# Reordering the front of an embedding and bilinear-tower kernel: which engine splits, picks and sums first

## The chip, the cores and the metric
One core of a Trainium2 chip. The metric is the device time of one execution in microseconds, the median of the runs of a kernel. The times of the kernel before: 193.78, 191.56 and 191.67 us.

## The reference, cut to what matters
For each of 2048 samples, 16 rows of embedding tables are looked up by `ids` (16 columns each), combined with the sample's dense features `x0` (39 x 16) in a bilinear form, and the 256 results go through a tower of three layers.

```python
e = stack([tbl_f[ids[:, f]] for f in range(16)], axis=1)            # 2048 x 16 x 16
A = repeat(x0, 16, axis=1);  Bm = repeat(e_as_xl, 39, axis=2)...     # n = 16 * 39 pairs
z = einsum('bnh,bnd,nk,khd,kd->bkh', A, Bm, alpha, w, hv)
h = concatenate([z.reshape(2048, 256), dense_ctx], axis=1)
h = maximum(h @ W_top1 + b_top1, 0); h = maximum(h @ W_top2 + b_top2, 0)
y = h @ W_top3
```
(In the program `e` plays `xl`, and `r_x0` the features. Nine of the tables are small, with 1000 or 1250 rows; seven have 12500 or 125000.)

## The kernel before
**Halves and steps.** The samples are taken in 8 halves of 256 (a half is two tiles of 128). Each half has 5 steps, 40 in all. Step s makes one product on VectorE (`multiply`, line 598): a window of e against an 8-row block of x0, 128 x 2048. TensorE contracts it into z (`contract`, line 841). After 5 steps ScalarE keeps z and TensorE runs the tower: l1, l2, l3 (lines 766, 773, 779, 787).

**Where e comes from.** Rows of the seven larger tables come by indirect DMAs that GpSimd issues (line 438), two tiles each, 14 for a half, in three groups of 6, 2 and 6. Rows of the nine small tables (HOT) are picked by TensorE. An id is split into a row of 125 and a place in it. `group_ids` (lines 501, 503) makes the row numbers from the transposed ids, TensorE broadcasts them over the partitions (an "ids" job of `fill_t`, line 759), ScalarE casts them to ids_b (`empty`, line 627), VectorE compares (`make_plane`, line 453) to one-hot planes, and `pick_rows` (line 806) multiplies these with the table. `make_mask` (lines 511 to 525) makes the mask of places; `keep_rows` (lines 474, 488) masks what was picked and sums it into e. A "fill" or "pick" i is one such group of picks, a keep i the VectorE work on it: 0 to 3 belong to half 0, 4 to 6 to half 1. The table is held as three bf16 parts whose sum is the fp32 value: ScalarE casts a part (`keep_part`, line 674), VectorE subtracts it (`split_off`, line 496), three parts for each of two packs of tables.

**From e to the product.** ScalarE spreads e into e_cols (`spread_e`, line 654), TensorE turns it (`turn_windows(n, j)`, line 829, three turns for a half, j = 0 serves two steps, 1 one and 2 two). `IDLE_TURNS` puts transposes of the identity (line 820) ahead of three turns; their results are overwritten. The matrix m_w for `contract` is made once in the front: alpha in three bf16 parts (lines 554, 557), `sum_ab` (line 850) with constant windows, ab_t kept by ScalarE (`keep_ab`, line 663), `sum_m` (line 864) against v_diag, `cut_m` (line 684).

**What sets the order.** Each engine's program is written out by hand, and semaphores tie them. The front is a straight list for each engine ahead of `for s in range(STEPS)`; inside the loop the tables `PLANE_STEPS`, `PICK_STEPS`, `KEEP_STEPS`, `JOBS` and `CONTRACTS` say which step has which planes, picks, keeps, tower or ids jobs and contracts. Ids of halves 0 to 3 go by TensorE, of later halves by a store to DRAM and a broadcast load by SyncE. SyncE's and ScalarE's queues issue the loads in program order. win_bank[0] to [2], bank 5 and two t_banks hold what TensorE makes. A contract of 8 matmuls shows as 16 records in the trace, since fp32 matmuls have two; a turn of 2 or 4 transposes and a row of 10 idle turns show as many as they are.

## Time and profile before
| what | us |
|---|---|
| median of 3 runs | 191.67 |
| profiled execution | 189.79 |
| its span | 188.0 |
| TensorE busy | 168.2 |
| VectorE busy | 150.8 |
| GpSimd busy | 111.0 |
| ScalarE busy | 63.2 |

The profiled execution has 1.79 us around its span. Shares of busy time mean little by themselves here: TensorE's idle time lies in one part of the span, and what counts is which wait ends last there. In a timeline row the number in brackets is the engine's idle time before the row and what ended it.

### The profile page before, as it was taken

To read this page: it belongs to the slowest core of one execution; us is meant where nothing else is said; L and a number is where in the kernel's file an instruction comes from. 1 tells how busy PE (TensorE), PEld (TensorE's weight loads), DVE (VectorE), ACT (ScalarE), POOL (GpSimd) and SP (SyncE) were. 2 spreads that over 40 slices of the span, in tenths; PEclk is the share of its full clock that TensorE was granted. 3 is DMA by queue.
4 is the path that set the end of the run, shared out by engine and by line. 5 is a ranking of instruction groups with operands and counts; after the bars stand their busy time and mean duration, and the time that the engine had idled before them with its cause. 6 is when DMAs were issued, how large, how long until landed. Compare 5 with 4: busy or idle time off the path is not lost.

```text
span 188.0 us, 5323 instructions
## 1 busy us (share of the span) xinstructions
PE 168.2 (89%) x2238; PEld 127.9 (68%) x2238; DVE 150.8 (80%) x220; ACT 63.2 (34%) x190; POOL 111.0 (59%) x116
## 2 busy tenths in 40 slices
PE   5357596991999979999999999999999999999994
PEld 1156584780769856977787879696968786686682
DVE  3968798579199999499999999999899989777000
ACT  3276628214135113321244034312521242351232
POOL 2877777757427777572778777777777777000000
PEclk9759789997599999999999999999999999999999
DMA  4986956938689988666638892976565661000000
GB/s 70 345 255 99 265 188 200 149 81 197 160 331 305 316 315 201 159 235 229 164 78 300 285 227 68 329 224 215 181 239 138 146 221 18 2 0 3 0 0 4
DMA packets 14448, 32.64 MB, mean 174 GB/s; under 512 B 6435, under 2 KB 10320, under 8 KB 11344
## 3 DMA queue, kind: packets, MB, share of 16 engines
q1 hardware_dynamic: 9717, 29.95, 52.2%
q0 software_dynamic: 3584, 0.92, 5.0%
q10 hardware_dynamic: 1124, 1.43, 2.5%
q8 instruction: 18, 0.29, 0.6%
q14 instruction: 5, 0.04, 0.1%
HBM read 32.25 MB, written 0.05 MB: 172 GB/s over the span
## 4 chain that ended last, share of the span: by engine, by line
PE 78%; DVE 8%; ACT 5%; DMA 3%; issue 2%; SPq 2%; ACTq 0%; DVEq 0%
PE bank L841 18%; PE bank L773 16%; PE bank L806 14%; PE bank L779 14%; PE bank L829 5%; PE bank L766 5%; DMA table<-tbl_dram 3%; DVE e L488 3%; PE bank L864 2%; PE bank L820 2%; DVE masked L474 2%; PE bank L759 2%; ACT e_cols L654 2%; SPq L370 2%; PE bank L787 1%
## 5 line engine op out<-in xcount | busy, mean ns | idle before, releaser
L438 POOL DMA_INDIRECT e<-tbl_dram,ids_all x112 | 110.8, 990 | 48.0 <-issue 32.0
L598 DVE TENSOR_TENSOR prod<-x,bank 128x2048 f32<-128x2048 f32 x40 | 90.3, 2279 | 8.3 <-issue 5.3
L841 PE MATMUL bank<-prod,m_w 128*32 128x256 f32 x640 | 39.4, 387 | 0.0
L806 PEld LDWEIGHTS bank<-parts,onehot 125*128 125x128 bf16 x864 | 31.1, 101 | 5.1 <-issue 2.5
L806 PE MATMUL bank<-parts,onehot 125*128 125x64 bf16 (+1 forms) x864 | 32.3, 200 | 1.3 <-ACT parts L674 1.3
L773 PE MATMUL bank<-tower,w_z 128*128 128x256 f32 x128 | 31.4, 389 | 0.0
L779 PE MATMUL bank<-tower,w 128*128 128x256 f32 x128 | 30.5, 381 | 0.1
L841 PEld LDWEIGHTS bank<-prod,m_w 128*32 128x32 f32 x640 | 19.1, 111 | 14.1 <-issue 4.0
L773 PEld LDWEIGHTS bank<-tower,w_z 128*128 128x128 f32 x128 | 23.1, 190 | 5.2 <-ACT tower L678 2.7
L779 PEld LDWEIGHTS bank<-tower,w 128*128 128x128 f32 x128 | 23.3, 191 | 3.4 <-ACT tower L631 0.5
L488 DVE TENSOR_REDUCE e<-masked 128x32 f32<-128x160 f32 (+4 forms) x61 | 23.5, 434 | 0.9
L654 ACT COPY e_cols<-e 128x128 f32<-128x128 f32 x80 | 18.5, 306 | 11.1 <-DVE e L488 11.1
L631 ACT ACTIVATE tower<-bank,b_w 128x256 f32<-128x256 f32 x32 | 13.4, 470 | 26.0 <-PE bank L773 26.0
L633 ACT ACTIVATE tower<-bank,b_w 128x256 f32<-128x256 f32 x16 | 7.6, 474 | 42.8 <-PE bank L779 42.8
L474 DVE TENSOR_TENSOR masked<-bank,mask 128x320 f32<-128x320 f32 (+6 forms) x50 | 16.1, 362 | 6.5 <-PE bank L806 4.0
L829 PE MATMUL bank<-consts,e_cols 128*128 128x128 f32 x80 | 14.3, 295 | 4.3 <-ACT e_cols L654 4.3
L829 PEld LDWEIGHTS bank<-consts,e_cols 128*128 128x128 f32 x80 | 11.8, 194 | 7.0 <-ACT e_cols L654 3.6
L759 PE MATMUL bank<-ids_half,pick 9*125 9x256 f16 x36 | 7.0, 297 | 10.3 <-ACT ids_b L627 9.0
L627 ACT CAST ids_b<-bank 125x512 f16<-125x512 f32 (+1 forms) x20 | 10.0, 544 | 12.7 <-PE bank L759 12.6
L453 DVE TENSOR_SCALAR onehot<-ids_b,row_of 125x2304 bf16<-125x2304 f16 (+2 forms) x18 | 13.3, 751 | 0.7 <-ACT ids_b L627 0.7
L759 PEld LDWEIGHTS bank<-ids_half,pick 9*125 9x125 f16 x36 | 3.7, 134 | 13.7 <-ACT ids_b L627 10.3
L766 PE MATMUL bank<-ctx_x,ctx_w 16*128 16x256 f32 x64 | 9.1, 400 | 0.0
(48 smaller groups left out, 68.2 us busy)
## 6 DMA issues: line engine op xcount, KB each, us to landing
x<-x_dram SPq DMA_DIRECT2D x16, 1024.0 KB, 6.3
x<-x_dram SPq DMA_DIRECT2D x16, 512.0 KB, 5.9
ids_b<-ids_half_dram SPq DMA_DIRECT2D x4, 576.0 KB, 8.7
e<-tbl_dram,ids_all POOLq DMA_INDIRECT x112, 4.6
prod<-windows_c_dram ACTq DMA_DIRECT2D x1, 768.0 KB, 6.4
prod<-windows_c_dram ACTq DMA_DIRECT2D x1, 512.0 KB, 4.4
w_z<-w_z_dram SPq DMA_DIRECT2D x1, 512.0 KB, 7.5
w<-w_dram SPq DMA_DIRECT2D x1, 512.0 KB, 7.1
```

Of the source, the lines that this page charges most:

```text
L438: nc.gpsimd.indirect_dma_start(out=e[:, tile, f * D:(f + 1) * D], out_offset=None, in_=t[f"tbl_{f}"][:, :], in_offset=bass.IndirectOffsetO ...
L474: made = nc.vector.tensor_tensor(masked[:, i % 2, cols].rearrange("p (f m d) -> p f m d", m=m, d=D), o_bank[i % 2][:, cols].rearrange("p ( ...
L488: made = nc.vector.tensor_reduce(dst, src, AX.X, ALU.add)
L598: nc.vector.tensor_tensor(prod[:, s % NPROD, :].rearrange("p (q b) -> p q b", q=HP), x0[:, tile % NX, :].rearrange("p (q b) -> p q b", q=H ...
L654: made = nc.scalar.copy(dst, src)
L759: made = nc.tensor.matmul(out[0:TP, (f - m) * HB:(f - m + 1) * HB], pick[:, f:f + 1].to_broadcast([len(HOT), TP]), ids_half[:, n * HB:(n + ...
L766: nc.tensor.matmul(t_bank[(at + block) % 2][:, block // 2 * HB:(block // 2 + 1) * HB], ctx_w[rows, block * P:(block + 1) * P], ctx_x[rows, ...
L773: made = nc.tensor.matmul(out[:, i * HB:(i + 1) * HB], w1_z[:, a, w], z_t[:, n % 2, a, :], start=False, stop=a == 1, skip_group_check=True)
L779: made = nc.tensor.matmul(out[:, 0:HB], w2[:, k, m * P:(m + 1) * P], h1[:, k, :], start=k == 0, stop=k == 3)
L806: made = nc.tensor.matmul(o_bank[i % 2][:, at:at + m * D], onehot[:, n % 2, g, HOT.index(f), tile * P:(tile + 1) * P], parts[:, part, KT_A ...
L829: made = nc.tensor.transpose(win_bank[j][:, i * HB + bt * P:i * HB + (bt + 1) * P], src, ident)
L841: made = nc.tensor.matmul(z_bank[q * ZW:(q + 1) * ZW, a * HB:(a + 1) * HB], m_w[:, UNIT_OF[g], hp * ZW:(hp + 1) * ZW], prod[:, s % NPROD, ...
```

## The change
The computation stays as it was. On VectorE the first pack's parts are all made by `split_first` (three casts and two subtractions), ScalarE's `keep_part` keeps to the second pack. Only ids of halves 0 and 1 are cast at the start, those of halves 2, 3 and 4 to 7 behind products 2 and 4. The place mask of half 0 and the first planes stand ahead of the parts, alpha's parts behind. On TensorE the picks 0 and 1 (`pick_first`) stand ahead of the sums of alpha and go part by part; the first turn stands between the first 48 and the other 72 of these sums; the ids jobs of half 1 are spread among the m sums. Picks and keeps of half 1 move one step or so on, ids jobs of halves 2 and 3 from steps 1 to 4 to steps 2 to 4. The idle turns are gone. x0's first tile is loaded ahead of the second pack; the small last rows of the first pack's tables go by ScalarE's queue, and the windows are issued only once the first pack has landed.

```diff
-PLANE_STEPS = {1: [1, 1], 2: [4, 5], 3: [7, 8], ...
-PICK_STEPS = {1: [2, 2, 3], 2: [6, 7, 7], ...
-KEEP_STEPS = {1: [2, 3, 3], 2: [7, 8, 8], ...
+PLANE_STEPS = {1: [2, 2], 2: [5, 5], 3: [7, 8], ...
+PICK_STEPS = {1: [3, 3, 3], 2: [6, 7, 7], ...
+KEEP_STEPS = {1: [3, 4, 4], 2: [7, 8, 8], ...
...
-        JOBS.setdefault(2 * _n - 3 + _j // 5, []).append(("ids", _n, _j))
+        JOBS.setdefault(2 + _j // 5 if _n == 2 else 4, []).append(("ids", _n, _j))
...
-IDLE_TURNS = {(0, 1): 4, (0, 2): 10, (1, 0): 10}
+IDLE_TURNS = {}
...
@@ sync
+            load_x0(0)
             load_table(1)
-            load_x0(0)
...
-            sp.wait_ge(ids_cast, 2)
+            sp.wait_ge(ids_cast, 4)
...
@@ vector
+            def split_first():
+                dve.wait_ge(in_table[0], 16 * len(TABLE_LOADS[0]) * len(PACKS[0]))
+                for n in range(3):
+                    src = table_of(0) if n == 0 else rests[0][n - 1]
+                    if n > 0:
+                        dve.wait_ge(first_left, n)
+                    nc.vector.tensor_copy(parts_of(0, n), src).then_inc(first_split, 1)
+                    if n < 2:
+                        dve.wait_ge(first_split, n + 1)
+                        nc.vector.tensor_tensor(rests[0][n], src, parts_of(0, n), ALU.subtract).then_inc(first_left, 1)
...
-            group_ids(1, HB, B)
+            group_ids(1, HB, 2 * HB)
+            make_mask(0, 0, 2)
+            for g in range(G):
+                make_plane(0, g, 0)
+            split_first()
             for n in range(3):
...
-            split_off(0, 0)
-            make_mask(0, 0, 2)
-            split_off(0, 1)
+            keep_rows(0)
+            keep_rows(1)
+            split_off(0)
             for g in range(G):
                 make_plane(0, g, 1)
...
                 multiply(s)
                 for i in KEEPS.get(s, []):
                     keep_rows(i)
+                if s == 0:
+                    split_off(1)
+                    spread_v()
+                elif s == 1:
+                    make_mask(1, 2, NT)
                     keep_rows(2)
                     keep_rows(3)
+                elif s == 2:
+                    group_ids(2, 2 * HB, 4 * HB)
+                elif s == 4:
+                    group_ids(3, 4 * HB, B)
...
@@ scalar
+            for f in PACKS[0]:
+                act.dma_start(table_rows(f, lo, hi), dram_rows(f, lo, hi)).then_inc(in_table[0], 16)
...
+            keep_part(0)
+            spread_e(0, 0)
+            keep_part(1)
+            for ft in range(2):
                 keep_ab(ft)
+            for job in JOBS[BEFORE][IDS_JOBS:IDS_JOBS + 2]:
+                empty(job)
+            for ft in range(2, FT):
+                keep_ab(ft)
+            keep_part(2)
...
@@ tensor
+            pick_first()
             sum_ab(0)
             sum_ab(1)
+            turn_windows(0, 0)
             for ft in range(2, FT):
                 sum_ab(ft)
+            for job in JOBS[BEFORE][IDS_JOBS:IDS_JOBS + 2]:
+                fill_t(job)
             sum_m(0)
+            fill_t(JOBS[BEFORE][IDS_JOBS + 2])
             pick_rows(2)
             pick_rows(3)
             sum_m(1)
+            fill_t(JOBS[BEFORE][IDS_JOBS + 3])
             sum_m(2)
+            fill_t(JOBS[BEFORE][IDS_JOBS + 4])
```

What stands in a row on TensorE from the first ids broadcasts (L759) to the matmuls of the second turn (L829), before. L850 are alpha's sums, L806 picks, L864 m sums, L820 idle turns:

```order
L759 MATMUL bank<-ids_half,pick 125x256 x9
L850 MATMUL bank<-prod,alpha_p 32x128 x120
L806 MATMUL bank<-parts,onehot 128x80 x18
...
L864 MATMUL bank<-v_diag,tower 128x256 x2
L829 MATMUL bank<-consts,e_cols 128x128 x4
L759 MATMUL bank<-ids_half,pick 125x256 x2
L806 MATMUL bank<-parts,onehot 128x80 x6
...
L864 MATMUL bank<-v_diag,tower 128x256 x4
L759 MATMUL bank<-ids_half,pick 125x256 x4
```

And now, where L778 are the broadcasts, L822 and L844 picks, L888 alpha's sums, L867 turns, L902 m sums:

```order
L778 MATMUL bank<-ids_half,pick 125x256 x9
L822 MATMUL bank<-parts,onehot 128x80 x6
...
L888 MATMUL bank<-prod,alpha_p 32x128 x48
L867 MATMUL bank<-consts,e_cols 128x128 x4
L888 MATMUL bank<-prod,alpha_p 32x128 x72
L778 MATMUL bank<-ids_half,pick 125x256 x4
L902 MATMUL bank<-v_diag,tower 128x256 x2
L778 MATMUL bank<-ids_half,pick 125x256 x2
L844 MATMUL bank<-parts,onehot 128x80 x6
```

The picks moved ahead of all sums of alpha; 72 of these sums, four broadcasts and the first m sum moved behind the first turn.

On TensorE around half 1's first turn (L829, L867), before; L841 and L879 are contracts, L766 and L785 the first sums of the tower:

```order
L841 MATMUL bank<-prod,m_w 32x256 x8
L806 MATMUL bank<-parts,onehot 128x64 x24
L759 MATMUL bank<-ids_half,pick 125x256 x6
L841 MATMUL bank<-prod,m_w 32x256 x8
L820 MATMUL bank<-consts 128x128 x10
L829 MATMUL bank<-consts,e_cols 128x128 x4
L759 MATMUL bank<-ids_half,pick 125x256 x3
L841 MATMUL bank<-prod,m_w 32x256 x8
L766 MATMUL bank<-ctx_x,ctx_w 128x256 x4
```

And now:

```order
L844 MATMUL bank<-parts,onehot 128x64 x42
L778 MATMUL bank<-ids_half,pick 125x256 x3
L879 MATMUL bank<-prod,m_w 32x256 x8
L867 MATMUL bank<-consts,e_cols 128x128 x4
L778 MATMUL bank<-ids_half,pick 125x256 x9
L879 MATMUL bank<-prod,m_w 32x256 x8
L785 MATMUL bank<-ctx_x,ctx_w 128x256 x4
```

The ten idle turns are gone, and all nine broadcasts of half 3 stand behind the turn, where three stood (six were ahead of it).

On VectorE at the start, before; L501 and L503 are `group_ids`, L554 and L557 alpha's parts, L453 planes, L496 subtractions:

```order
L501 TENSOR_SCALAR ids_q<-tower,inverse 9x1792
L503 TENSOR_SCALAR ids_half<-ids_q 9x1792
L554 CAST alpha_p<-alpha 128x5x16
...
L554 CAST alpha_p<-alpha_r 128x5x16
L453 TENSOR_SCALAR onehot<-ids_b,row_of 125x1024 x2
L496 TENSOR_TENSOR prod<-table,parts 125x608
L511 TENSOR_SCALAR id_q<-ids_all 128x2x2 x2
```

And now, with L462 for the planes, L508 and L511 for the parts, L580 for alpha's and L483 for the first keep:

```order
L544 TENSOR_TENSOR mask<-id_q,places 128x2x20 x2
L462 TENSOR_SCALAR onehot<-ids_b,row_of 125x1024 x2
L508 CAST parts<-table 125x608
L511 TENSOR_TENSOR prod<-table,parts 125x608
L508 CAST parts<-prod 125x608
L511 TENSOR_TENSOR prod<-prod,parts 125x608
L508 CAST parts<-prod 125x608
L580 CAST alpha_p<-alpha 128x5x16
...
L483 TENSOR_TENSOR masked<-bank,mask 128x240
```

The mask and the planes stand ahead of the parts, which VectorE now casts itself, and alpha's parts stand behind them.

## Rows read from the trace of the kernel before

**Rows 1.** Granted clock of TensorE in the span's 40 slices, from the page (tenths).
```profile
PEclk9759789997599999999999999999999999999999
```

**Rows 2.** GpSimd's and SyncE's timelines, and SyncE's waits (total, times, longest), 0 to 60.
```profile
5.17 2.08 POOL L438 DMA_INDIRECT e<-tbl_dram,ids_all  x1 [0.30 <-issue]
...
11.52 0.94 POOL L438 DMA_INDIRECT e<-tbl_dram,ids_all  x1 [0.30 <-issue]
...
16.89 1.85 SPq L363 DMA_DIRECT2D x<-x_dram  x3
...
SPq L363 <- DMA e<-tbl_dram,ids_all: 3.8, 1, 3.8
```

**Rows 3.** VectorE's timeline to 18.4: start, us, engine line op, out<-in, count, [idle before].
```profile
4.88 1.13 DVE L501 TENSOR_SCALAR ids_q<-tower,inverse 9x1792 f32<-9x1792 int32 x1
...
6.04 1.08 DVE L503 TENSOR_SCALAR ids_half<-ids_q 9x1792 f16<-9x1792 f32 x1
...
8.28 0.87 DVE L453 TENSOR_SCALAR onehot<-ids_b,row_of 125x1024 bf16<-125x1024 f16 x2
...
11.56 0.38 DVE L511 TENSOR_SCALAR id_q<-ids_all 128x4 f32<-128x4 int32 x4
...
12.83 0.78 DVE L496 TENSOR_TENSOR prod<-prod,parts 125x608 f32<-125x608 f32 x1
...
15.77 0.54 DVE L474 TENSOR_TENSOR masked<-bank,mask 128x240 f32<-128x240 f32 x2 [0.54 <-issue]
...
17.62 0.78 DVE L488 TENSOR_REDUCE e<-masked 128x32 f32<-128x160 f32 x3
```

**Rows 4.** ScalarE's timeline: first tables cast, ab_t kept, a spread of half 1.
```profile
10.12 0.70 ACT L674 CAST parts<-table 125x608 bf16<-125x608 f32 x1 [3.52 <-DMA table<-tbl_dram]
...
14.25 1.78 ACT L663 COPY tower<-bank 128x128 f32<-128x128 f32 x10
...
44.96 0.91 ACT L654 COPY e_cols<-e 128x128 f32<-128x128 f32 x4 [4.01 <-DVE e L488]
```

**Rows 5.** TensorE's timeline, 11 to 38.
```profile
11.76 3.05 PE L850 MATMUL bank<-prod,alpha_p 128*32 128x128 bf16 x120
...
19.40 0.75 PE L829 MATMUL bank<-consts,e_cols 128*128 128x128 f32 x4 [1.90 <-ACT e_cols L654]
...
21.83 3.22 PE L806 MATMUL bank<-parts,onehot 125*128 125x80 bf16 x60 [1.33 <-ACT parts L674]
...
27.37 2.00 PE L864 MATMUL bank<-v_diag,tower 128*128 128x256 f32 x8
...
31.47 0.44 PE L829 MATMUL bank<-consts,e_cols 128*128 128x128 f32 x2 [1.04 <-ACT e_cols L654]
...
35.16 2.94 PE L806 MATMUL bank<-parts,onehot 125*128 125x80 bf16 x84
```

**Rows 6.** TensorE's timeline, 46 to 69.
```profile
46.41 0.68 PE L759 MATMUL bank<-ids_half,pick 9*125 9x256 f16 x2 [3.86 <-ACT ids_b L627]
...
47.02 1.93 PE L841 MATMUL bank<-prod,m_w 128*32 128x256 f32 x16
...
48.89 2.40 PE L820 MATMUL bank<-consts 128*128 128x128 f32 x10
...
51.08 0.98 PE L829 MATMUL bank<-consts,e_cols 128*128 128x128 f32 x4
...
52.45 1.07 PE L841 MATMUL bank<-prod,m_w 128*32 128x256 f32 x16
...
68.32 0.72 PE L829 MATMUL bank<-consts,e_cols 128*128 128x128 f32 x4 [1.39 <-ACT e_cols L654]
```

**Rows 7.** VectorE's timeline, keeps 5 and 6 and a product.
```profile
42.00 0.75 DVE L474 TENSOR_TENSOR masked<-bank,mask 128x320 f32<-128x320 f32 x2
...
44.84 2.28 DVE L598 TENSOR_TENSOR prod<-x,bank 128x2048 f32<-128x2048 f32 x1
```

**Rows 8.** ScalarE's casts of ids, from the page's costliest groups.
```profile
L627 ACT CAST ids_b<-bank 125x512 f16<-125x512 f32 (+1 forms) x20 | 10.0, 544 | 12.7 <-PE bank L759 12.6
```

More of the change, by code:

```diff
@@ L366, in load_table @@
             def load_table(p):
+                lo, hi = TABLE_LOADS[p][0]
                 for f in PACKS[p]:
-                    rows = t[f"tbl_{f}"].rearrange("(r k) d -> r (k d)", r=TP)
-                    for lo, hi in TABLE_LOADS[p]:
-                        sp.dma_start(table[lo:hi, KT_AT[f]:KT_AT[f] + KT[f], :].rearrange("r k d -> r (k d)"), rows[lo:hi, :]
-                                     ).then_inc(in_table[p], 16)
+                    sp.dma_start(table_rows(f, lo, hi), dram_rows(f, lo, hi)).then_inc(in_table[p], 16)
             def load_ids(n):
@@ L490, in keep_rows, with split_off @@
                 made.then_inc(rows_kept, 1)
-            def split_off(p, n):
-                ks = slice(KT_AT[PACKS[p][0]], KT_AT[PACKS[p][0]] + PACK_K[p])
-                dve.wait_ge(table_split, 3 * p + n + 1)
-                nc.vector.tensor_tensor(rests[p][n], table[:, ks, :] if n == 0 else rests[p][0], parts_of(p, n),
-                                        ALU.subtract).then_inc(table_left, 1)
+            def split_first():
[8 more added lines that the diff above has]
+                        nc.vector.tensor_tensor(rests[0][n], src, parts_of(0, n), ALU.subtract).then_inc(first_left, 1)
+            def split_off(n):
+                dve.wait_ge(table_split, n + 1)
+                nc.vector.tensor_tensor(rests[1][n], table_of(1) if n == 0 else rests[1][0], parts_of(1, n), ALU.subtract).then_inc(table_left, 1)
             def group_ids(at, lo, hi):
@@ L756, in fill_t @@
                 if kind == "ids":
-                    pe.wait_ge(ids_cast, 1 if n == 0 else 2)
+                    pe.wait_ge(ids_cast, n + 1 if n < 2 else 3)
                     for f in range(m, min(m + 2, len(HOT))):
@@ L789, in fill_t, with pick_first @@
                 made.then_inc(t_filled, 1)
+            def pick_first():
+                pe.wait_ge(hot_made, G)
+                for part in range(3):
+                    pe.wait_ge(first_split, part + 1)
+                    for i in range(2):
+                        _, (tile,), kinds = FILLS[i]
+                        at = 0
+                        for kind, cut in enumerate(kinds):
+                            m = PLACES[kind]
+                            for f in KINDS[kind][cut]:
+                                for g in range(G):
+                                    made = nc.tensor.matmul(o_bank[i][:, at:at + m * D], onehot[:, 0, g, HOT.index(f), tile * P:(tile + 1) * P],
+                                                            parts[:, part, KT_AT[f] + g * m:KT_AT[f] + (g + 1) * m, :],
+                                                            start=part == 0 and at == 0 and g == 0, stop=part == 2 and g == G - 1, skip_group_check=True)
+                                at += m * D
+                        if part == 2:
+                            made.then_inc(rows_picked, 1)
             def pick_rows(i):
@@ L894, in _ @@
             sum_m(1)
-            for job in JOBS[BEFORE][IDS_JOBS + 1:IDS_JOBS + 3]:
-                fill_t(job)
+            fill_t(JOBS[BEFORE][IDS_JOBS + 3])
             sum_m(2)
-            for job in JOBS[BEFORE][IDS_JOBS + 3:]:
-                fill_t(job)
+            fill_t(JOBS[BEFORE][IDS_JOBS + 4])
             for s in range(STEPS):
@@ L905, in _ @@
                         contract(unit)
-                    for i in PICKS[2]:
-                        pick_rows(i)
                 if s == 4:
```

106 lines of the change are left out of this document (42 added, 64 removed).

## The prediction

> **What bounds the kernel now.** I read four views, in this order. First the slices of the page [rows 1]: TensorE's granted clock dips at several places in the first quarter of the span and is full after that. Then the timeline of TensorE: every idle stretch of any length stands before 68.32 us, and from there the chain of waits is TensorE work without a break [rows 6]. So the time is fixed by two things: when TensorE reaches the turn at 68.32 (half 2's first window), and the work that it has left then, which the change does not touch. The third and fourth views are the timelines of VectorE and ScalarE for the front [rows 3, 4, 7], with the waits of the queues [rows 2].
>
> I measure the front by four marks, each the end or start of a turn of windows (line 829), since VectorE's products wait for them and everything after follows the products:
> - T, end of the first turn: 19.40 + 0.75 = 20.15 [rows 5].
> - X, end of the second: 31.47 + 0.44 = 31.91 [rows 5].
> - Y, end of half 1's first: 51.08 + 0.98 = 52.06 [rows 6].
> - Z, start of half 2's first: 68.32 [rows 6].
> The new span is 188.0 plus the shift of Z.
>
> **Up to T: earlier by some 2.4 us.** The cast of the 1792 later columns of ids (1.13 + 1.08 us) shrinks to 256 columns: a seventh of 2.2 would be 0.3, but small instructions here have a floor near 0.35 each, so 0.75 for the pair behind 4.88 [rows 3]; VectorE is free at 5.65. The mask (from 11.56 until the subtraction at 12.83, 1.3 us) and the two planes (0.87) follow, to 7.9 [rows 3]. The first parts are now three casts and two subtractions, all on VectorE. A subtraction takes 0.79. A cast of 608 columns on VectorE isn't in this trace: by the cast of 1792 (1.08) it is 0.37 or more, at the rate of a subtraction 0.79. I take 0.56, as part of the 1.08 doesn't scale: 3 x 0.56 + 2 x 0.79 + 4 x 0.03 for the hand-overs gives 3.4, so 11.3 (between 10.7 and 12.0 by the bounds). It needs the first tables, which were there at 10.1 [rows 4], when 1.3 MB of windows were on the way beside them; the windows are now issued after them, and the small last pieces of the tables leave on ScalarE's queue by some 4.2 (four issues of 0.4 behind the alpha load), so the tables don't bind unless they land after 7.9. Alpha's five small instructions (1.3) end at 12.5. The first two keeps took from 15.77 to 18.3 [rows 3], 2.6; they end at 15.2 instead of 18.4.
> But the spread into e_cols also needs the first six gathers. The sixth was issued at 11.52 and SyncE, which waits for the same semaphore, went on only at 16.89: it landed then [rows 2]. GpSimd starts no earlier, as its ids come as before. So rows at 15.2 meet a gather at about 16.9 (if nothing changes), or less, as x0's first megabyte is no longer issued at the same moment. I take 15.8, a little under the middle of 15.2 and 16.9. Spread 0.91 [rows 4], turn 0.95 at the low clock (as the 0.98 in [rows 6]): T = 15.8 + 0.91 + 0.95 = 17.7. Bounds: 16.8 (gathers cost nothing, turn at full clock) and 18.8.
> On these gathers a rule bears. The second gather took 2.08 us where others take 0.94 [rows 2], while VectorE ran the long casts [rows 3]. The Trainium skill (SBUF — State Buffer, section Who interferes with whom) says that casts and tensor_scalars in the two-port mode lock GpSimd out of descriptor writing for their whole length; the trace agrees with it there. By it the shorter ids cast gives back some 1.1 us of gather and the three new casts (3 x 0.56) take 1.7, so T would be some 0.5 later than with free gathers, inside my bounds.
>
> **T to X: 11.8 becomes 15.3.** This is where I expect the gain to go. Before, alpha's sums, ab_t and the first picks were all done ahead of T; from T on only picks 2 and 3 and two m sums stood in the way. Now behind T on TensorE come: 72 of the 120 sums of alpha (3.05 x 0.6 = 1.8 at the low clock [rows 5]), two id broadcasts (0.9), so T + 2.7. ScalarE casts those two, 0.54 each [rows 8], until T + 3.4 and then keeps ab_t's last six pieces (1.78 x 0.6 = 1.07 [rows 4]): T + 4.5. In parallel VectorE does product 0 (2.28 [rows 7]), split_off (0.8, as the subtraction) and v's spread (under 1): T + 3.8. So the first m sum starts at T + 4.5 instead of ahead of T; it is half of the later ones, which took 2.00 at full clock [rows 5]: 1.0, or 2.0 at the low one; I take 1.5, T + 6.0. A broadcast (0.4), then the 60 picks: 3.22 was at the low clock [rows 5], by the 84 picks in 2.94 it is 2.1 at full; 2.7: T + 9.1. Two m sums of 2.0 and a broadcast of 0.3: T + 13.4. From the last m sum's end to X it took 29.37 to 31.91, 2.5 us, with two casts of ids in between; now one of these stands there: 2.0. X = T + 15.4, less 0.1 for overlaps. Bounds: 13.7 (full clock throughout) and 16.3. VectorE (product 1, the mask of the other rows, keeps 2 and 3, some 7 us together) is ready by T + 11.2, so it is hidden. X = 17.7 + 15.3 = 33.0, 1.1 later than before.
>
> **X to Y: 20.2 becomes 16.1.** The 24 idle turns go. The last ten cost most: 2.4 us at the low clock, between a contract and a turn whose e_cols was ready before [rows 6]. Half 1's picks leave the path: turn (0, 2) no longer stands behind them. New sequence from X on VectorE: product 2 (2.28), group_ids of 512 columns (between 0.75 and 2.2 by size: 0.95), two planes of 2304 columns (0.87 at 1024, so 0.87 to 1.96: 1.55), product 3 (2.25): X + 7.0; keep 4 (two thirds of keeps 5 and 6, which hold 512 and 256 columns and took 2.84 from 42.00 to 44.84 [rows 7]: 1.9): X + 8.9; product 4 (2.25): X + 11.2; keeps 5 and 6: X + 14.1. Spread 0.95, turn 0.98: Y = X + 16.1. TensorE's own work in that time (three products contracted at 1.0 each, five broadcasts, picks 2.94 and another third of that) fits: its picks 4 start at X + 5.4 and are done for keep 4 at X + 6.9. Y = 33.0 + 16.1 = 49.1, 3.0 earlier than before. Bounds 15.3 and 17.0.
>
> **Y to Z: 16.3 becomes 18.5.** Half 3's five id broadcasts, partly done ahead of Y before, now all stand behind it and go at ScalarE's pace of 0.54 a cast [rows 8]: contract 4 starts at Y + 2.4 instead of Y + 0.4 (52.45). TensorE comes out of an idle stretch of 4.5 us. In the old trace a stretch of 3.86 us was followed by the low clock (5 tenths in the slice from 47.0 to 51.7 [rows 1]), and it was there that the idle turns stood; contract 4 ran at full clock, 1.07 for 16 records, against 1.93 for contract 3 [rows 6]. I give contract 4 the 1.93: 0.86 more. From there the chain is TensorE's up to product 7, then VectorE's, which has also both planes of half 2 behind product 5, in part hidden. Placed row by row with the same durations, product 7 starts at Y + 7.4, keep 7 ends at Y + 11.6, product 8 at 14.6, keeps 8 and 9 at 17.5, spread, Z = Y + 18.5. Bounds: 17.6 (contract 4 at full clock) and 20.
> The Trainium skill (TensorE: Matmul & The Clock Gate, section Why this matters for your kernels) advises against idle gaps between bursts of matmuls, and so against taking the idle turns out; the trace agrees as far as that gap goes. By it alone the loss is the 0.86 that I count; the turns themselves cost 2.4.
> SyncE: the store of ids now waits for the fourth cast, about 49.5 instead of 44.0, but no longer stands behind 1.5 MB just issued, so x0's next tiles leave near 52, 1 us later than before; product 8 needs the first of them at about 62. Hidden, unless a load of x0 takes ten us.
>
> **Sum.** T 17.7, X 33.0, Y 49.1, Z 67.6 against 68.32: 0.7 earlier. Span 187.3; the profiled execution took 189.79 for a span of 188.0, so 189.1; the median of the runs is 191.67, 1.88 above the profiled one: 191.0 us.
>
> **Rivals.**
> 1. The head start survives (chance 0.25, of which 0.09 faster by over 2%). TensorE stays at its full clock from T, so X = T + 13.7, Y = X + 15.3, Z = Y + 17.6. With T = 17.7 Z is 64.3, 4.0 earlier, 187.7 us; with half of these savings, 189.3. For it: the low clock of the front is seen only after stretches with little work. Against: there is such a stretch before T, and another of 1.8 us behind it, so all three savings together are unlikely.
> 2. The clock makes it slower (0.17, of which 0.03 slower by over 2%). Without idle turns TensorE is at half clock through contract 4, its bias sums (1.1) and half 0's first l1 (1.8): another 2.0 to 2.9 behind Y, and the first m sum and all 60 picks low behind T, 1.0. It decides from the point where the clock has not risen when contract 4 starts. Z = 67.6 + 3.0 = 70.6: 194.0 us. For it: the ten turns before Y took 2.40 us [rows 6], so the clock hadn't risen in 4.9 us of work since 46.41. Against: contract 4 is itself some 4 us behind the work's start, and the id broadcasts fill most of these.
> 3. The gathers hold T (0.13). They land at 16.9 or later since windows and x0 now share the engines with them and the new casts block GpSimd: T = 18.8, all else as forecast, Z 68.7: 192.1 us. For it: 2.08 in [rows 2]. Against: GpSimd got through the next ones at one each 1.25.
> 4. The forecast itself: 0.45, own range 190.0 to 192.2.
>
> **Range and chances.** 80% from 188.5 to 193.3, which leaves out only the full form of the first two rivals. Faster by over 2% (about what a measurement here tells from no change; below 187.8) 0.09, within 2% 0.88, slower by over 2% 0.03.
>
> **What would show it.** Right: T near 17.7 with the spread ending a wait for a gather, not for VectorE; TensorE idle between alpha's last sums and the first m sum and again before X; X later than 31.9; Y near 49; Z within 1 us of 68.32; no idle TensorE after it. Wrong: X at or before 31.9 (then the m sums were not late), contract 4 at 1.07 us, VectorE waiting for x0 at product 8, or idle TensorE after Z.

## The result, and the profile after

The changed kernel takes 197.74 us (median of 10 runs, 195.17 to 199.0) against 191.58 us for the kernel before (10 runs). Some executions of every kernel take a few per cent longer, so each ratio to the kernel before, here and below, compares the undisturbed executions alone, and three of the profiles below (the gap filled, the front filled, the new front with the old steps) are of longer ones. The ratio is 1.029, 95% interval 1.024 to 1.034: slower, and outside the predicted range. The profiled execution took 197.29 us, with a span of 195.2.

The four marks of the prediction, and the stretches between them, in us:

| | forecast | after | before |
|---|---|---|---|
| T | 17.7 | 19.90 | 20.15 |
| T to X | 15.3 | 16.92 | 11.76 |
| X to Y | 16.1 | 16.62 | 20.15 |
| Y to Z | 18.5 | 22.13 | 16.26 |
| Z | 67.6 | 75.57 | 68.32 |
| span | 187.3 | 195.2 | 188.0 |

Z moved by 7.25 us and the span by 7.2, so the frame of the prediction held: everything behind Z is the same work without a break. The front is 8.0 us longer than forecast: 2.2 in T, 1.6 behind it, 0.5 ahead of Y, 3.6 behind Y.

The page of after begins so (the answers to [rows 1] and to the table of before):

```profile
span 195.2 us, 5282 instructions
...
PE 173.7 (89%) x2214; PEld 129.9 (67%) x2214; DVE 153.3 (79%) x227; ACT 61.7 (32%) x187; POOL 111.1 (57%) x116
...
PEclk9999999999655999999999999999999999999999
```

TensorE is busy 5.5 us more than the 168.2 of before, though 24 idle turns went: the same matmuls run longer. The digits 6, 5, 5 cover 48.8 to 63.4 us. TensorE's timeline (start, us, instruction, [idle before it and what ended it]) shows what ran there:

```profile
15.94 1.47 PE L888 MATMUL bank<-prod,alpha_p 128*32 128x128 bf16 x48 [3.39 <-DMA prod<-windows_c_dram]
...
18.80 1.10 PE L867 MATMUL bank<-consts,e_cols 128*128 128x128 f32 x4 [1.38 <-ACT e_cols L680]
...
24.82 2.05 PE L902 MATMUL bank<-v_diag,tower 128*128 128x256 f32 x4 [1.85 <-ACT tower L687]
...
27.42 3.20 PE L844 MATMUL bank<-parts,onehot 125*128 125x80 bf16 x60
...
46.72 1.07 PE L879 MATMUL bank<-prod,m_w 128*32 128x256 f32 x16
...
52.34 1.10 PE L867 MATMUL bank<-consts,e_cols 128*128 128x128 f32 x4 [4.55 <-ACT e_cols L680]
...
56.48 1.93 PE L879 MATMUL bank<-prod,m_w 128*32 128x256 f32 x16
...
58.35 2.08 PE L785 MATMUL bank<-ctx_x,ctx_w 16*128 16x256 f32 x8
...
60.35 3.78 PE L792 MATMUL bank<-tower,w_z 128*128 128x256 f32 x8
```

Two low stretches are seen. Between X and Y contract 3 still took 1.07; then TensorE idled 4.55 us, and the turn, contract 4 (1.93), the bias sums (the first sums of the tower, 2.08) and l1 (3.78) all ran at half speed. And behind T one m sum of 4 records took 2.05, as long as 8 records in [rows 5], and 60 picks took 3.20. The windows view (TensorE's granted clock is the entry of 0.50, 0.97 or 1.00) dates the end of the low stretch behind Y:

```profile
27.00:30.00 3.00, 3.00 (x48) 2.67 (x48) 1.72 (x8) 1.11 (x3) 2.39 (x3) 1.00 0.15 15
...
52.00:58.00 6.00, 5.22 (x29) 2.77 (x29) 5.16 (x6) 3.48 (x8) 1.60 (x2) 0.50 0.28 83
58.00:64.00 6.00, 6.00 (x21) 4.00 (x18) 1.48 (x1) 0.99 (x3) 3.99 (x5) 0.50 1.05 370
64.00:68.00 4.00, 4.00 (x58) 3.79 (x57) 3.42 (x5) 1.95 (x7) 2.33 (x3) 0.97 0.95 242
```

From 52 to 64 the clock was at 0.50, the lower of its two levels (1.2 GHz), with TensorE busy 11.2 of these 12 us. The third loss is on ScalarE:

```profile
17.09 0.75 ACT L696 CAST parts<-table 125x672 bf16<-125x672 f32 x1 [6.72 <-DMA table<-tbl_dram]
17.75 0.90 ACT L680 COPY e_cols<-e 128x128 f32<-128x128 f32 x4
```

The spread that opens T stood behind `keep_part(0)`, and that waited 6.72 us for the second pack of tables.

### The profile page after: what moved, and what is told of

Its sections match the earlier page's. It is cut to its first block, busy times and chain, and to the rows that moved or that the text cites. A ratio compares the mean times of both kernels' runs of the same rounds, so it can differ in the third digit from the quotient of the medians.

```text
span 195.2 us, 5282 instructions
## 1 busy us (share of the span) xinstructions
PE 173.7 (89%) x2214; PEld 129.9 (67%) x2214; DVE 153.3 (79%) x227; ACT 61.7 (32%) x187; POOL 111.1 (57%) x116
## 4 chain that ended last, share of the span: by engine, by line
PE 74%; DVE 8%; DMA 5%; issue 4%; ACT 4%; SPq 3%; DVEq 0%
PE bank L879 16%; PE bank L792 16%; PE bank L798 13%; PE bank L844 12%; PE bank L867 6%; DMA table<-tbl_dram 5%; PE bank L785 5%; DVE prod L615 3%; DVE e L497 2%; PE bank L778 2%; PE bank L902 2%; SPq L380 2%; DVE masked L483 2%; ACT ids_b L653 1%; PE bank L806 1%
## 5 line engine op out<-in xcount | busy, mean ns | idle before, releaser
L615 DVE TENSOR_TENSOR prod<-x,bank 128x2048 f32<-128x2048 f32 x40 | 90.4, 2278 | 13.7 <-issue 10.6
L879 PE MATMUL bank<-prod,m_w 128*32 128x256 f32 x640 | 39.4, 387 | 0.0
L792 PE MATMUL bank<-tower,w_z 128*128 128x256 f32 x128 | 33.2, 406 | 0.0
L844 PEld LDWEIGHTS bank<-parts,onehot 125*128 125x128 bf16 x816 | 29.3, 101 | 3.3 <-issue 2.4
L844 PE MATMUL bank<-parts,onehot 125*128 125x64 bf16 (+1 forms) x816 | 30.3, 200 | 0.0
L879 PEld LDWEIGHTS bank<-prod,m_w 128*32 128x32 f32 x640 | 19.1, 111 | 14.0 <-issue 3.8
L792 PEld LDWEIGHTS bank<-tower,w_z 128*128 128x128 f32 x128 | 24.2, 199 | 5.9 <-ACT tower L700 2.3
L680 ACT COPY e_cols<-e 128x128 f32<-128x128 f32 x80 | 18.5, 304 | 13.8 <-DVE e L497 13.8
L867 PE MATMUL bank<-consts,e_cols 128*128 128x128 f32 x80 | 15.0, 305 | 8.3 <-ACT e_cols L680 8.3
L483 DVE TENSOR_TENSOR masked<-bank,mask 128x320 f32<-128x320 f32 (+6 forms) x50 | 16.0, 362 | 5.7 <-PE bank L844 5.7
L867 PEld LDWEIGHTS bank<-consts,e_cols 128*128 128x128 f32 x80 | 12.0, 196 | 11.8 <-issue 9.2
L462 DVE TENSOR_SCALAR onehot<-ids_b,row_of 125x2304 bf16<-125x2304 f16 (+2 forms) x18 | 13.5, 767 | 0.1
L778 PE MATMUL bank<-ids_half,pick 9*125 9x256 f16 x36 | 9.6, 386 | 3.6 <-DVE ids_half L522 2.3
L778 PEld LDWEIGHTS bank<-ids_half,pick 9*125 9x125 f16 x36 | 5.1, 179 | 8.8 <-issue 5.2
L785 PE MATMUL bank<-ctx_x,ctx_w 16*128 16x256 f32 x64 | 10.0, 434 | 0.0
```

The costliest lines, as they stand in the source:

```text
L483: made = nc.vector.tensor_tensor(masked[:, i % 2, cols].rearrange("p (f m d) -> p f m d", m=m, d=D), o_bank[i % 2][:, cols].rearrange("p ( ...
L615: nc.vector.tensor_tensor(prod[:, s % NPROD, :].rearrange("p (q b) -> p q b", q=HP), x0[:, tile % NX, :].rearrange("p (q b) -> p q b", q=H ...
L680: made = nc.scalar.copy(dst, src)
L778: made = nc.tensor.matmul(out[0:TP, (f - m) * HB:(f - m + 1) * HB], pick[:, f:f + 1].to_broadcast([len(HOT), TP]), ids_half[:, n * HB:(n + ...
L785: nc.tensor.matmul(t_bank[(at + block) % 2][:, block // 2 * HB:(block // 2 + 1) * HB], ctx_w[rows, block * P:(block + 1) * P], ctx_x[rows, ...
L792: made = nc.tensor.matmul(out[:, i * HB:(i + 1) * HB], w1_z[:, a, w], z_t[:, n % 2, a, :], start=False, stop=a == 1, skip_group_check=True)
```

## The experiments

Two theories at the start. A: the low clock behind Y (and behind T) is the loss, because the idle turns are gone. B: the clock is low because of how much of TensorE's work was moved into and behind its gaps, and the turns by themselves do little. For T: the loads' new order, against the gathers. Ratios are to the kernel before on the same chip, with 95% intervals; marks are from one profiled execution each. T is the mark that such a profile tells least of: in the ten kernels with the changed front and the loads as in the change it lies between 18.81 and 21.75. T to X lies between 15.77 and 17.17 in the eight kernels that leave TensorE's list there as the change has it.

### 1. The idle turns, put back and taken out
```diff
# after, with
-IDLE_TURNS = {}
+IDLE_TURNS = {(0, 1): 4, (0, 2): 10, (1, 0): 10}
```


> The changed kernel with the idle turns of the kernel before. Theory C (the clock after half 1's first turn): the low stretch from 52.3 to 64 us ends some 6 us earlier, contract 4 takes about 1.07 instead of 1.93, the bias sums 1.1 instead of 2.08, the first l1 1.99 instead of 3.78; the turns themselves cost up to 2.4 ahead of that turn, unless the wait for e_cols covers them. Net 2 to 5 us faster than the changed kernel, about 193 to 195. Rival (the order of the front and the loads made all of the loss): turns only add, 198 to 200, and the low stretch stays.

```diff
# before, with
-IDLE_TURNS = {(0, 1): 4, (0, 2): 10, (1, 0): 10}
+IDLE_TURNS = {}
```


> The kernel before without its idle turns, nothing else. Theory C: the 2.4 us of turns ahead of half 1's first turn go, but contract 4, the bias sums and the first l1 run at the low clock, 0.9 + 1.0 + 1.8: 1 to 3 us slower than before, 192.5 to 195. Rival (the turns only cost, as the 2.3 us shift of the prediction): 189 to 190.

Measured: 1.033 (1.021 to 1.044) for the first, 0.992 (0.985 to 1.000) for the second, whose marks move by no more than 0.5 us in its profile. TensorE in the changed kernel with the turns:

```profile
47.77 1.31 PE L858 MATMUL bank<-consts 128*128 128x128 f32 x10
...
52.31 0.74 PE L867 MATMUL bank<-consts,e_cols 128*128 128x128 f32 x4 [3.23 <-ACT e_cols L680]
...
55.83 1.93 PE L879 MATMUL bank<-prod,m_w 128*32 128x256 f32 x16
```

And in the kernel before without them:

```profile
34.27 3.64 PE L841 MATMUL bank<-prod,m_w 128*32 128x256 f32 x32
...
48.69 1.94 PE L841 MATMUL bank<-prod,m_w 128*32 128x256 f32 x16
50.56 1.12 PE L829 MATMUL bank<-consts,e_cols 128*128 128x128 f32 x4
...
52.33 1.07 PE L841 MATMUL bank<-prod,m_w 128*32 128x256 f32 x16
```

Behind Y theory A falls in both directions. Ten turns end 3.2 us before the real turn; that one is at full clock, but behind it the clock falls all the same. Without any turns the old order has contract 4 at full clock.

The small sum for the kernel before hides two effects. Ahead of Y the turn now starts directly behind contract 3, and from the start of contract 3 to Y it takes 2.99 us instead of 5.04: 2.05 of the prediction's 2.4 are there. But behind X, where four turns had stood ahead of half 0's second turn, the two contracts took 3.64 instead of the 1.93 of before, and the 84 picks behind them 3.23 instead of 2.94. In the changed kernel the ten turns ahead of Y stand inside a wait and cost nothing (X to Y 16.30 with them, 16.62 without).

### 2. The order of the loads, and two broadcasts early
```diff
# after, with
-            load_x0(0)
             load_table(1)
+            load_x0(0)
```


> The changed kernel with the second pack of tables issued ahead of x0's first tile, as before. Theory L (loads): ScalarE waits 6.7 us for these tables, until 17.07, ahead of the first spread; with them early the spread starts with the gathers at about 15.5 to 16.9 and the first turn ends at 18.0 to 19.2 instead of 19.9, the windows may come earlier too; 1 to 1.5 us faster than the changed kernel, about 196. Rival: the gathers land no earlier than 16.9, and nothing is gained (197.5).

Measured: 1.022 (1.011 to 1.033), T 18.83. ScalarE:

```profile
11.42 0.75 ACT L696 CAST parts<-table 125x672 bf16<-125x672 f32 x1 [1.90 <-DMA table<-tbl_dram]
...
16.68 0.91 ACT L680 COPY e_cols<-e 128x128 f32<-128x128 f32 x4 [4.51 <-DMA e<-tbl_dram,ids_all]
```

x0's first megabyte ahead of them had delayed the tables by 5.7 us in this pair of profiles (11.42 against 17.09). With them in time the sixth gather is what ends the wait, and the spread starts 1.1 earlier. Both causes stand one behind the other. The profiles of the other kernels bear it out: with the loads as changed the cast of these tables starts between 16.20 and 18.94 in nine of ten, the spread directly behind it, and T is 19.01 to 21.75. In the tenth (two broadcasts early) the tables came at 13.39, the gather ended the wait, and T is 18.81. With tables first the two profiles have the cast at 11.42 and 10.91 and T at 18.83 and 18.17. So the loads' order costs from nothing to some 3 us, depending on when the tables land.

```diff
# after, with
-        JOBS.setdefault(2 + _j // 5 if _n == 2 else 4, []).append(("ids", _n, _j))
+        JOBS.setdefault(2 + _j // 5 if _n == 2 else (3 if _j < 4 else 4), []).append(("ids", _n, _j))
```


> The changed kernel with the first two of half 3's five id broadcasts ahead of half 1's first turn. Theory O (the five broadcasts behind the turn, paced by ScalarE's casts): contract 4 starts 1.0 us earlier, 0.5 to 1 us faster than the changed kernel (196.5 to 197). Theory C alone: the clock stays low as long after the turn, so the gain is that 1.0 us or less, or more if the clock rises earlier with it.

Measured: 1.043 (1.030 to 1.056). A miss: Y came at 55.6, since on ScalarE the casts of step 3 stand behind the spread of Y. ScalarE, then TensorE:

```profile
50.14 0.91 ACT L680 COPY e_cols<-e 128x128 f32<-128x128 f32 x4 [8.92 <-DVE e L497]
50.96 0.85 ACT L653 CAST ids_b<-bank 125x512 f16<-125x512 f32 x2
```
```profile
51.59 1.11 PE L778 MATMUL bank<-ids_half,pick 9*125 9x256 f16 x4 [5.95 <-ACT ids_b L653]
```

The moved broadcasts filled both banks, the next waited 5.95 us for a cast that waited for the keeps, and contract 3 stood behind it. An edit to one engine's list has to be followed on the one that empties its banks.

### 3. The gap ahead of Y filled; the broadcasts behind Y moved; both
Is it the idle gap, or what runs behind the turn?

```diff
# after, with
-IDLE_TURNS = {}
+IDLE_TURNS = {(1, 0): 34}
```


> The changed kernel with 34 idle turns ahead of half 1's first turn, which fill TensorE's wait of 4.55 us for e_cols at the full clock (0.13 us each). Theory C (the clock after this wait costs 3 to 4.5 us): the turn starts as early as before (52.3), the low stretch of 52 to 64 us is gone or much shorter, contract 4 takes 1.07, the bias sums 1.1, the first l1 1.99; from Y to Z 17.5 to 18.5 instead of 22.1, so 193 to 194.5. Rival (the low clock comes from the five id broadcasts behind the turn, which leave the array little to do, whatever stood ahead): the clock falls again behind the turn, as in the run with ten turns, and the time stays 197 to 198.5.

Measured: 1.012 (1.000 to 1.024), Y to Z 22.0. TensorE:

```profile
47.13 3.93 PE L858 MATMUL bank<-consts 128*128 128x128 f32 x34
...
51.71 0.74 PE L867 MATMUL bank<-consts,e_cols 128*128 128x128 f32 x4 [0.65 <-ACT e_cols L680]
52.38 0.64 PE L778 MATMUL bank<-ids_half,pick 9*125 9x256 f16 x4
...
53.49 1.72 PE L778 MATMUL bank<-ids_half,pick 9*125 9x256 f16 x5 [0.46 <-ACT ids_b L653]
55.13 1.94 PE L879 MATMUL bank<-prod,m_w 128*32 128x256 f32 x16
57.00 2.08 PE L785 MATMUL bank<-ctx_x,ctx_w 16*128 16x256 f32 x8
59.01 3.78 PE L792 MATMUL bank<-tower,w_z 128*128 128x256 f32 x8
```

The gap is gone and the turn is at full clock (0.74), the first two broadcasts as well (0.64 for 4 records), and the clock falls between those and the last ones. Filling the gap alone gives back nothing behind Y in this profile. The ratio rests on two executions (193.16 and 195.92); no profile shows what the faster one did.

```diff
# after, with
-        JOBS.setdefault(2 + _j // 5 if _n == 2 else 4, []).append(("ids", _n, _j))
+        JOBS.setdefault(2 + _j // 5 if _n == 2 else 6, []).append(("ids", _n, _j))
```


> The changed kernel with half 3's five id broadcasts behind half 0's second l1 (step 6) instead of ahead of contract 4 (step 4). Theory O+C (these broadcasts hold contract 4 back by 3.0 us and prolong the low clock): contract 4 starts at Y + 0.1; with the clock up 4 to 5 us after the wait, Y to Z becomes 17 to 18.5 instead of 22.1: 193 to 195. Rival C alone (the low stretch lasts some 12 us whatever stands in it): Y to Z 19 to 20, 195 to 196.

Measured: 1.033 (1.026 to 1.041), Y to Z 23.06; neither theory had it. TensorE:

```profile
53.03 1.94 PE L879 MATMUL bank<-prod,m_w 128*32 128x256 f32 x16
...
61.81 1.97 PE L792 MATMUL bank<-tower,w_z 128*128 128x256 f32 x8
...
66.55 1.08 PE L867 MATMUL bank<-consts,e_cols 128*128 128x128 f32 x4
67.42 3.25 PE L798 MATMUL bank<-tower,w 128*128 128x256 f32 x8
```

Contract 4 directly behind the turn is low too, with the gap alone ahead of it; the clock is back for the second l1 (1.97), and the same five broadcasts, now behind it, bring it down once more: l2 (the tower's second layer) took 3.25. So here the gap and the broadcasts each suffice. The next two runs complete the square.

```diff
# after, with (i1, filled and split: both edits; j2, split alone: the first)
-        JOBS.setdefault(2 + _j // 5 if _n == 2 else 4, []).append(("ids", _n, _j))
+        JOBS.setdefault(2 + _j // 5 if _n == 2 else (4 if _j < 4 else 6), []).append(("ids", _n, _j))
-IDLE_TURNS = {}
+IDLE_TURNS = {(1, 0): 34}
```


> The changed kernel with the wait ahead of half 1's first turn filled (34 idle turns, as in the run with the gap filled) and half 3's five id broadcasts split: two behind that turn, three behind half 0's second l1. Theory B (five broadcasts in a row after a wait bring the clock down, alone the filling or the moving doesn't help): the clock stays up through contract 4, the bias sums and l1: contract 4 at 1.07, bias sums 1.13, l1 1.99, Y to Z 16.5 to 18 instead of 22.1, 192.5 to 194.5. Rival (the clock falls there whatever stands in it): Y to Z stays above 20.

> The changed kernel with half 3's broadcasts split 2 and 3, nothing filled. It completes the square of filled and split. Theory B (both are needed): contract 4, the bias sums and part of the first l1 run at half speed, as the wait of 4.55 us brings the clock down; Y to Z 20 to 21, 196 to 197.5. Rival (the row of five broadcasts alone is the cause): Y to Z 18 to 18.7, 194 to 195.

| Y to Z | broadcasts as changed | split 2 and 3 |
|---|---|---|
| gap as it is | 22.13 | 21.22 |
| gap filled | 22.0 | 18.24 |

Ratios: both 1.018 (1.013 to 1.024), the split alone 1.028 (1.020 to 1.036). TensorE with both:

```profile
48.46 3.93 PE L858 MATMUL bank<-consts 128*128 128x128 f32 x34
...
53.72 0.64 PE L778 MATMUL bank<-ids_half,pick 9*125 9x256 f16 x4
54.29 1.07 PE L879 MATMUL bank<-prod,m_w 128*32 128x256 f32 x16
55.40 1.13 PE L785 MATMUL bank<-ctx_x,ctx_w 16*128 16x256 f32 x8
56.46 1.99 PE L792 MATMUL bank<-tower,w_z 128*128 128x256 f32 x8
```

Every row is at full clock. The two edits give 0.9 (split) and 0.1 us (filled) alone and 3.9 together. Not all of the 3.9 is the clock's: with the broadcasts split in both, the filled gap takes 3.0 us off (21.22 to 18.24), and the rest comes with the split, which lets contract 4 start at Y + 0.5 instead of Y + 3.0.

Each cell is one profile. The mean granted clock of all four executions of a kernel supports the corner: 0.99 to 1.00 with both edits, 0.93 to 0.97 with the gap filled alone, 0.91 to 0.97 with the split alone. The ratios separate both (1.018) from the split alone (1.028) only weakly, and from the gap filled alone (1.012) not at all; T was 21.75 in the profile with both and 19.01 in that with the gap filled.

### 4. The change in two halves
```diff
# g3: before, with the step tables, ids jobs and IDLE_TURNS = {} of after
# g4: after, with the step tables and ids jobs of before (the ids cast of halves 2 and 3 goes with them)
# both: the picks of step 2 go with the step tables, too
-PLANE_STEPS = {1: [1, 1], 2: [4, 5], 3: [7, 8], ...
+PLANE_STEPS = {1: [2, 2], 2: [5, 5], 3: [7, 8], ...
...
-        JOBS.setdefault(2 * _n - 3 + _j // 5, []).append(("ids", _n, _j))
+        JOBS.setdefault(2 + _j // 5 if _n == 2 else 4, []).append(("ids", _n, _j))
```


> The kernel before with the steps of the changed one (planes, picks, keeps and id jobs of halves 1 to 3, no idle turns) and its own front. Theory (two losses, one in each part): T and X as before (20.2, 31.9), X to Y 16.6 instead of 20.2, Y to Z 22.1 instead of 16.3: span 190 to 191, time 192 to 194, about 2 us slower than before. Rival (all of the loss is in the front): 188 to 189.

> The changed kernel's front with the steps of the kernel before (ids of halves 2 and 3 cast behind product 1, no idle turns). Theory (two losses): T 19.9, X 36.8, then X to Y 20 and Y to Z 16.3: some 5 us slower than before, 195 to 197. Rival (the front's loss is given back, since the steps take it up): below 194.

| | T | T to X | X to Y | Y to Z | ratio |
|---|---|---|---|---|---|
| g3, old front, new steps | 21.45 | 12.21 | 17.21 | 22.13 | 1.011 (1.007 to 1.016) |
| g4, new front, old steps | 20.61 | 16.05 | 19.89 | 19.5 | from its profile alone |

X to Y shortens with the new steps alone (20.2 to 17.2), and T to X belongs to the new front. With the old front the new steps win 3 us and lose 6 behind Y, where they take 22.13 with either front.

But the old steps are not safe behind Y either. The expectation for g4 was 16.3 and its profile has 19.5. Its gap is 3.86 us, as before, and the instructions from it to the first l1 are those of the kernel before without idle turns, in the same order:

```profile
57.30 1.94 PE L878 MATMUL bank<-prod,m_w 128*32 128x256 f32 x16
...
61.17 3.50 PE L791 MATMUL bank<-tower,w_z 128*128 128x256 f32 x8
```

These are contract 4 and the first l1, which took 1.07 and 1.99 in that kernel (16.27 from Y to Z, with the old front). What differs ahead of them is the front, and the execution. So the steps alone do not decide whether the clock comes back, and what does was not found: no run moved the same steps in time, and the rows of each kernel come from one execution.

### 5. T to X
Is the m sum late by the clock, or by the casts and broadcasts ahead of it?

```diff
# h1: after, with
-IDLE_TURNS = {}
+IDLE_TURNS = {(0, 0): 8}
...
             pick_first()
+            for _ in range(12):
+                nc.tensor.matmul(z_bank[:], zeros[:, 0:P], zeros[:], start=True, stop=True)
...
+            for _ in range(6):
+                nc.tensor.matmul(z_bank[:], zeros[:, 0:P], zeros[:], start=True, stop=True)
             sum_m(0)
```
(What these matmuls write is overwritten.)

> The changed kernel with filler matmuls in TensorE's waits of the front: 12 of 512 columns between the first picks and alpha's sums, 8 idle turns ahead of the first turn, 6 of 512 columns ahead of the first m sum; their results are overwritten. Theory (from T to X the doubled durations cost some 2 to 3 us): the first turn takes 0.75, alpha's 72 sums 1.1, the m sum 1.1, the 60 picks 2.1; T to X 14 to 15 instead of 16.9, and 1.5 to 3 us come off the changed kernel's 197.7. Rival (T to X is the order's alone, as ScalarE's and VectorE's instructions pace it): T to X stays within 0.7 of 16.9.

```diff
# h2: after, with the first two broadcasts of half 1 behind sum_m(0) on TensorE,
# and their casts behind keep_part(2) on ScalarE
-            for job in JOBS[BEFORE][IDS_JOBS:IDS_JOBS + 2]:
-                fill_t(job)
             sum_m(0)
...
+            for job in JOBS[BEFORE][IDS_JOBS:IDS_JOBS + 2]:
+                fill_t(job)
```


> The changed kernel with the first two id broadcasts of half 1 behind the first m sum on TensorE, and their casts behind ab_t and the last part on ScalarE. Theory (the order on ScalarE holds the first m sum back): the m sum starts at T + 3.9 instead of T + 4.9, X comes 1 us earlier; 0.7 to 1.3 us off. Rival: nothing, as the same work still stands ahead of X on both engines.

Measured: with fillers 1.017 (1.009 to 1.024), T to X 13.73; with the m sum first 1.048 (1.035 to 1.060), T to X 17.47. TensorE with fillers:

```profile
20.66 1.32 PE L888 MATMUL bank<-prod,alpha_p 128*32 128x128 bf16 x72
...
24.82 1.13 PE L902 MATMUL bank<-v_diag,tower 128*128 128x256 f32 x4 [0.87 <-DVE v_diag L594]
...
26.24 2.00 PE L844 MATMUL bank<-parts,onehot 125*128 125x80 bf16 x60
...
39.26 1.51 PE L879 MATMUL bank<-prod,m_w 128*32 128x256 f32 x16
40.70 4.76 PE L844 MATMUL bank<-parts,onehot 125*128 125x80 bf16 x108
```

The same instructions in the same order, 3.2 us shorter, and where the forecast put its full-clock bound (13.7). Against the rows of after, 72 sums went from 2.11 to 1.32, the m sum from 2.05 to 1.13 and 60 picks from 3.20 to 2.00: 2.9 of the 3.2. Against all eight profiles of the unchanged stretch (15.77 to 17.17) the gain is 2.0 to 3.4; with all of it together (section 6) the stretch took 13.56.

The fillers do not hold the clock for good. Between X and Y it fell in this profile (the last two rows: contract 2 took 1.51 instead of 1.07, the 108 picks 4.76 instead of 3.64), and X to Y took 18.14 instead of 16.62: 1.5 us of the 3.2 were lost again. Moving the m sum ahead gains nothing: it then took 2.08, waited for v_diag, and the broadcasts took its place.

### 6. All of it together
```diff
# j1: after, with the edits of e3, h1 and i1
# i2: g3, with the edits of i1
# j3: i2, with IDLE_TURNS = {(0, 1): 10, (1, 0): 34}
```


> The changed kernel with the three mendings together: second pack of tables ahead of x0's first tile, the front's waits filled, the wait ahead of half 1's first turn filled and half 3's broadcasts split 2 and 3. Theory (the losses are these three and add up: 1.1 from the loads, 3.2 from the clock between T and X, 3.9 between Y and Z): T 18.8, X 32.6, Y 49, Z 67: 189 to 190.5, faster than before by 0.5 to 1%. Rival (something else is late once these are mended, or the mendings overlap): 192 to 194.

> The kernel before with its own front and the changed kernel's steps, the wait ahead of half 1's first turn filled and half 3's broadcasts split 2 and 3. Theory (the steps are worth their 3.5 us from X to Y once the clock doesn't fall behind Y): T and X as before, X to Y 16.6, Y to Z 17; Z near 66.5 instead of 68.3, 189 to 190.5, faster than before by some 1%. Rival: Y to Z above 20, 192 to 194.

> The fastest version so far (front of before, steps of the changed kernel, gap filled, broadcasts split) with ten idle turns ahead of half 0's second turn, where the two contracts took 2.96 us instead of 1.93. Theory (the clock is low there as well): X not later, the contracts 1.93, turn 0.75; 0.5 to 1.3 us off, 187.5 to 188.3. Rival (the idle turns push that turn back by what they save): 188.7 or more.

| | T | T to X | X to Y | Y to Z | median us | ratio |
|---|---|---|---|---|---|---|
| j1 | 18.17 | 13.56 | 16.15 | 17.69 | 187.85 | 0.979 (0.972 to 0.987) |
| i2 | 20.80 | 12.19 | 16.97 | 17.68 | 188.73 | 0.988 (0.980 to 0.995) |
| j3 | 21.09 | 12.10 | 15.29 | 17.69 | 187.79 | 0.978 (0.970 to 0.986) |

The changed front with its clock and its tables kept is faster than the kernel before, by 2.1% (0.979; the interval leaves open whether by more or less than 2%), TensorE's four turns of the marks at full clock:

```profile
17.51 0.66 PE L867 MATMUL bank<-consts,e_cols 128*128 128x128 f32 x4
...
31.32 0.41 PE L867 MATMUL bank<-consts,e_cols 128*128 128x128 f32 x2 [1.44 <-ACT e_cols L680]
...
47.14 0.74 PE L867 MATMUL bank<-consts,e_cols 128*128 128x128 f32 x4 [0.65 <-ACT e_cols L680]
...
65.57 0.72 PE L867 MATMUL bank<-consts,e_cols 128*128 128x128 f32 x4 [0.67 <-ACT e_cols L680]
```

So the losses of the change are the clock and the tables: mended, they take the ratio from 1.029 to 0.979, and Z from 75.57 to 65.57. That is 1.4 us better than the expectation for Z (67). The second version came out a little better than expected too, the third inside its range.

The old front with the new steps and filled gaps gets as far: the reordering of the first 20 us is worth nothing that these runs can tell from j3. j3's ten turns ahead of half 0's second turn kept the clock behind X: the two contracts took 1.93 us there instead of the 3.17 of i2, and X to Y went from 16.97 to 15.29. So idle turns do pay in that place, as in the kernel before. j3 (187.79) and j1 (187.85) cannot be told apart, and no other median is lower. How much of these 2% is the fillers' alone is open: the old steps with their own gap of 3.86 us filled were not run.

## Why the prediction was wrong

- **The frame was right.** Z decides, the work behind it is unchanged, TensorE has no idle time there: Z +7.25, span +7.2.
- **Up to T** (17.7, measured 19.90). The step that failed is the choice of the last release. The forecast weighed VectorE's rows at 15.2 and the sixth gather at 15.8; the third claimant, `keep_part(0)` ahead of the spread on ScalarE, wasn't followed, though x0's first megabyte was known to be moved ahead of the tables it waits for. It held ScalarE to 17.84. The turn then took 1.10, within 0.15 of the forecast's. With tables first, the gather's turn came at 16.7, against 15.8. So rival 3 was right that gathers land near 16.9, but they were not what held T here. Nor did the three new casts hold the gathers, for which the prediction had reckoned up to 1.7 us: the gathers issued beside them took 0.94 to 1.15, as others do.
- **T to X** (15.3, measured 16.92). The list of what stands in the way was right, and so was its full-clock bound: h1 has 13.73. Mis-sized is how much of it ran at half speed: the m sum was put at 1.5 and took 2.05, the picks at 2.7 and took 3.20. The clock cost 3.2 us (16.92 less 13.73; 2.0 to 3.4 over the eight profiles), where the forecast had 1.6.
- **X to Y** (16.1, measured 16.62) held term by term; the 0.5 more is VectorE's wait of 0.52 for the picks of keep 4, which the forecast had ready in time. That half 1's picks leave the path fits g3 and g4, which differ by 2.7 us here, though the low clock behind X has a share in that (84 picks took 3.80 in g4). Of the idle turns the forecast saw half: the ten ahead of Y cost 2.05 of its 2.4 us in the kernel before, but the others kept the clock behind X, where taking them out lost 1.7 on two contracts (section 1). In the new order neither matters: ahead of Y TensorE waits 4.55 us anyway, and behind X the clock was up (36.74, two contracts in 1.93).
- **Y to Z** (18.5, measured 22.13) carries the result. The step that failed is "I give contract 4 the 1.93: 0.86 more. From there the chain is TensorE's". The low clock did not end with contract 4 but near 64: the bias sums took 2.08 instead of 1.13, l1 3.78 instead of 1.99, the broadcasts ahead of contract 4 made it start at Y + 3.0 instead of Y + 2.4. That is 1.0 + 1.8 + 0.6 = 3.4 of the 3.6. Product 7 started at Y + 11.1 instead of Y + 7.4, and from it to Z it took the 11.1 of the forecast, 11.0. The full-clock bound of 17.6 is for the broadcasts in a row and was not tested: j1 (17.69) has them split.
- **The rivals.** Rival 2, slower by the clock, named this very mechanism and its point of decision, and priced it at up to 2.9 behind Y and 1.0 behind T. It got 0.17 because the kernel before recovered from a like gap in some 5 us; its 194.0 also stood on the early T. Rival 1 (the clock kept, Z 64.3, 187.7 us) is near what j1 measures with its fillers: Z 65.57, 187.85 us. That the two times agree to 0.2 us is partly luck, since Z is 1.3 us later, and the median lies 0.5 us above the profiled execution where the forecast had 1.88.
- **Idle turns as a cause.** A rule of the Trainium skill that the prediction weighed (TensorE: Matmul & The Clock Gate, section Why this matters for your kernels) warns of idle gaps between bursts. The trace agrees with it in part: the gap of 4.55 us is followed by 12 us at half clock, but with the gap filled the clock fell just the same (22.0), until the five broadcasts were split too (18.24). And the gap of 3.86 us was followed by some 5 us of low clock in the kernel before and by about 11 in g4.

## What to carry to other kernels

Where a change moves TensorE's small work together behind a gap, price the whole chain up to the next long dense stretch at half clock, not only the first instruction, and give the case in which the clock doesn't come back a real chance: here it cost some 3 us behind T and some 3 behind Y. Against a low clock one remedy may do nothing and two together all: in these profiles filling the gap gave 0.1, thinning the small matmuls 0.9, both 3.9. Before taking filler work out, look at every place where it stood: the same edit gave 2 us in one and lost as much in another, and the time did not move. When a load is moved ahead of another, follow the later one to everything that stands behind its waiter in that engine's list.

## What the runs showed of the hardware

- The record of the granted clock can be full where durations are not. In the changed kernel it reads 1.00 from 27 to 30 us, while the 60 picks of 27.42 took 3.20 us there, against 2.00 with the fillers; the m sum of 24.82 took 2.05 against 1.13. The page's slices have a 9 over all of the first 48.8 us, in which the turn of 18.80 took 1.10 against the 0.74 of the same turn with fillers. The durations of known shapes tell the clock; the slices hid the first loss.
- The second gather took 0.95 us instead of the 2.08 of [rows 2] once the two instructions of 1792 columns on VectorE had gone. It is 2.08 in all five profiles with the old front and 0.94 or 0.95 in all twelve with the new one:

```profile
5.42 0.95 POOL L447 DMA_INDIRECT e<-tbl_dram,ids_all  x1 [0.30 <-issue]
```

- A cast of 608 columns on VectorE took 0.46 us, nearer to the cast of 1792 (1.08) than to a subtraction of its size (0.79).
- Left open: why the kernel before recovers its clock some 5 us behind its gap of 3.86 us and g4 only after about 11 behind an equal one, and after in 12 us behind one of 4.55, with the same kinds of instruction; and why the second pack of tables lands anywhere between 13.39 and 18.94 when x0's first megabyte is issued ahead of it.
